# Two attention stages of a decoder kernel: head stacks laid out by on-chip transfers, and the last context block scored from both row halves

**Profiler page.** One profiled execution on the slowest core, in us unless ns is written; L12 is line 12 of the kernel. 1 busy time (PEld: TensorE's weight loads), 2 busy tenths in 40 slices (PEclk: granted clock), 3 DMA queues, 4 the chain that ended last, 5 costly groups with the idle time before them and its releaser, 6 DMA issues. The chain is left out here.

```text
span 2019.7 us, 36560 instructions
## 1 busy us (share of the span) xinstructions
PE 1960.6 (97%) x14461; PEld 990.5 (49%) x14461; DVE 1535.8 (76%) x2844; ACT 1403.1 (69%) x2523; POOL 99.0 (5%) x84
## 2 busy tenths in 40 slices
PE   7999999999999999999999999999999998999997
PEld 3555644444444444444444444444344444777755
DVE  6878899999999999999999961333788865444334
ACT  5974588888888888888888887332588873443321
POOL 0860000000000000000000000001100000000000
PEclk7999999999999999999999999999999999999999
DMA  4210000000000000000000000231000000000010
GB/s 146 84 53 0 1 2 2 2 1 2 1 1 2 2 1 2 2 1 2 2 1 2 2 1 2 76 121 50 1 1 1 1 1 0 1 1 1 17 29 29
DMA packets 24982, 32.57 MB, mean 16 GB/s; under 512 B 5935, under 2 KB 20303, under 8 KB 24558
## 3 DMA queue, kind: packets, MB, share of 16 engines
q1 hardware_dynamic: 23630, 28.17, 4.4%
q10 hardware_dynamic: 1184, 2.10, 0.3%
HBM read 29.61 MB, written 0.65 MB: 15 GB/s over the span
## 5 line engine op out<-in xcount | busy, mean ns | idle before, releaser
L1119 DVE TENSOR_REDUCE sb_max_partial<-ps_max_ps 128x1 f32<-128x512 f32 (+1 forms) x1664 | 977.2, 662 | 42.5 <-PE ps_max_ps L886 41.7
L1103 ACT ACTIVATE sb_probs<-ps_score_ps 128x512 f32<-128x512 f32 (+1 forms) x1632 | 874.4, 597 | 118.2 <-PE ps_score_ps L1024 71.7
L1024 PE MATMUL ps_score_ps<-sb_q_stack,sb_key_stack 64*128 64x512 f32 x1632 | 587.2, 444 | 3.9 <-ACT sb_probs L1103 3.4
L886 PE MATMUL ps_max_ps<-sb_key_stack,sb_q_stack 64*128 64x512 f32 (+1 forms) x1560 | 555.2, 437 | 0.0
L1013 PE MATMUL ps_acc_ps<-sb_probs,sb_val_ones 128*32 128x256 f32 x6528 | 465.0, 387 | 0.2 <-ACT sb_probs L1103 0.2
L1024 PEld LDWEIGHTS ps_score_ps<-sb_q_stack,sb_key_stack 64*128 64x128 f32 x1632 | 275.9, 184 | 321.4 <-ACT sb_probs L1103 257.6
L886 PEld LDWEIGHTS ps_max_ps<-sb_key_stack,sb_q_stack 64*128 64x128 f32 x1560 | 265.0, 184 | 9.7 <-DVE sb_max_partial L1119 7.4
L1013 PEld LDWEIGHTS ps_acc_ps<-sb_probs,sb_val_ones 128*32 128x32 f32 x6528 | 156.3, 108 | 207.5 <-issue 140.8
L1771 DVE TENSOR_REDUCE sb_s_max_partial<-ps_s_ps 128x1 f32<-128x512 f32 x256 | 158.5, 683 | 24.5 <-PE ps_s_ps L1617 24.4
L1758 ACT ACTIVATE sb_s_probs<-ps_s_ps 128x512 f32<-128x512 f32 x256 | 140.8, 597 | 30.8 <-PE ps_s_ps L1645 22.6
L1992 DVE TENSOR_SCALAR_CACHE_REDUCE sb_x_scores<-ps_x_score_ps 128x1024 f32<-128x1024 f32 (+1 forms) x56 | 62.0, 1110 | 69.4 <-PE ps_x_score_ps L1979 69.4
(11 more groups left out here) (310 smaller groups left out, 1869.0 us busy)
## 6 DMA issues: line engine op xcount, KB each, us to landing
sb_val<-c_rows SPq DMA_DIRECT2D x16, 512.0 KB, 3.7
sb_e_gate_rows<-e_gate_dram SPq DMA_DIRECT2D x15, 512.0 KB, 3.9
sb_e_w<-L_ffn_rW SPq DMA_DIRECT2D x30, 128.0 KB, 2.1
sb_e_w<-L_ffn_W_T SPq DMA_DIRECT2D x24, 128.0 KB, 2.1
sb_ctx_T<-ctx_T SPq DMA_DIRECT2D x1, 1664.0 KB, 10.1
sb_ctx_T<-ctx_T ACTq DMA_DIRECT2D x1, 1538.0 KB, 11.1
sb_x_T<-x_T SPq DMA_DIRECT2D x1, 512.0 KB, 3.9
sb_x_tok<-x ACTq DMA_DIRECT2D x1, 512.0 KB, 13.1
```

The costliest lines, as they stand in the source:

```text
L886: nc.tensor.matmul(bank((blk, u))[:, 0:n], queries, keys, start=True, stop=True).then_inc(tile_ready, 1)
L1024: nc.tensor.matmul(score_ps[:, e % 3, :], k.key_stack[rows(blk), c * P:(c + 1) * P], q_stack[rows(blk), blk // 2, j * HALF:(j + 1) * HALF] ...
L1103: nc.scalar.activation(probs[0:n, c % 3, j * HALF:(j + 1) * HALF], score_ps[0:n, e % 3, :], ACT.Exp).then_inc(exp_done, 1)
L1119: nc.vector.tensor_reduce(partial[:, blk % 2, h, r:r + 1], bank((blk, u))[:, 0:RANGES[r][1]], AX.X, ALU.max).then_inc(tile_used, 1)
```

**Timings so far.**

| what | value |
|---|---|
| median of 3 runs | 2021.26 us (2020.17 to 2021.42) |
| profiled execution, its own time | 2021.39 us |
| its span in the trace | 2019.7 us |
| TensorE, VectorE, ScalarE, GpSimd busy | 97%, 76%, 69%, 5% |
| mean granted TensorE clock | 0.987 |
| context attention, the exponentials (L1103) | 1632 of 597 ns mean, 874.4 us |
| self-attention, the exponentials (L1758) | 256 of 597 ns mean, 140.8 us |
| self-attention, the maxima (L1771) | 256 of 683 ns mean (its group holds a second form) |

**Computes.**

```python
# layer 0, context attention: 16 heads of 8 features; the 6404 context keys are shared by all heads
qh = (q @ w_q).reshape(B, L, 16, 8).transpose(0, 2, 1, 3)
k, v = kvp[..., :8], kvp[..., 8:]                     # kvp = c @ w_kv
attn_prob = softmax(einsum("bhid,bjd->bhij", qh, k) / np.sqrt(8), axis=-1)
out = einsum("bhij,bjd->bhid", attn_prob, v)          # then @ w_concat
# layer 1, self-attention: 16 heads of 8 features, keys of their own for each head
qkv = (x @ w_qkv + b_qkv).reshape(B, N, 3, 16, 8).transpose(2, 0, 3, 1, 4)
q = q + (q @ a_q) @ b_q * 2.0                         # v likewise
attn = softmax(einsum("bhnd,bhmd->bhnm", q, k) * 8 ** -0.5, axis=-1)
out = einsum("bhnm,bhmd->bhnd", attn, v)              # then @ w_proj + b_proj
```

**Modification.** Context attention: in the last block (15, rows 64 to 127), the second score of every chunk takes keys and queries from rows 0 to 63 instead. The keys stand in both halves already; the queries are copied down once by ScalarE, in block 1, into a buffer that only block 0 used, and the last shift is written there. The last block's scores rotate through five PSUM banks instead of three, and the weighing of values is issued two chunks at a time every four scores.

Self-attention: only pair 0 still goes through matmul, ScalarE and VectorE (4 products instead of 32). For the seven other pairs GpSimd splits the plain keys and queries once into high and low halves and fills the constant rows, and SyncE starts 16 transfers a pair (SBUF to SBUF, 8 partitions and 32 KB each), one pair after the other. The first max tile of each even block waits for its pair. Block 0's maxima run right behind the 4 products, with the mixed queries and the values made between them. In the first layer's mixer two semaphores are merged into others and two VectorE operations are linked.

```diff
+                if blk == NB - 1 and half == "B":
+                    to = q_first[TERMS:TERMS + 2, cols]
+                else:
+                    to = q_stack[lo:lo + 2, blk // 2, cols]
+                copy(to, bank((blk, half))[0:2, :]).then_inc(shift_ready[half], 1)
+            def lower_queries(act):
+                act.wait_ge(tile_used, TILES)
+                nc.scalar.copy(q_first[0:HALF_P, HALF:BLK], q_stack[rows(NB - 1), NT - 1, HALF:BLK].bitcast(F32))
...
+            LAST_BANKS = 5
+            def score_bank(blk, e):
+                if blk < NB - 1:
+                    return score_ps[:, e % 3, :]
+                i = e % LAST_BANKS
+                return score_ps[:, i, :] if i < 3 else max_ps[:, i - 1, :]
             def score(pe, blk, e):
                 c, j = divmod(e, JOBS)
                 if c == 0:
                     pe.wait_ge(shift_ready["AB"[j]], blk + 1)
-                if not (blk == 0 and e < 3):
-                    pe.wait_ge(exp_done, blk * EXPS + e - 2)
-                nc.tensor.matmul(score_ps[:, e % 3, :], k.key_stack[rows(blk), c * P:(c + 1) * P],
-                                 q_stack[rows(blk), blk // 2, j * HALF:(j + 1) * HALF], start=True,
-                                 stop=True).then_inc(score_ready, 1)
+                if blk < NB - 1 or e < 3:
+                    if not (blk == 0 and e < 3):
+                        pe.wait_ge(exp_done, blk * EXPS + e - 2)
+                elif e >= LAST_BANKS:
+                    pe.wait_ge(exp_done, blk * EXPS + e - LAST_BANKS + 1)
+                if blk == NB - 1 and j == 1:
+                    keys, queries = k.key_stack[0:HALF_P, c * P:(c + 1) * P], q_first[0:HALF_P, HALF:BLK]
+                else:
+                    keys = k.key_stack[rows(blk), c * P:(c + 1) * P]
+                    queries = q_stack[rows(blk), blk // 2, j * HALF:(j + 1) * HALF]
+                nc.tensor.matmul(score_bank(blk, e), keys, queries, start=True, stop=True).then_inc(score_ready, 1)
...
+                    elif blk == NB - 1:
+                        if e % 4 == 3 and e > 4:
+                            weigh(pe, blk, e // JOBS - 3)
+                            weigh(pe, blk, e // JOBS - 2)
...
+                if blk == NB - 1:
+                    weigh(pe, blk, NCH - 3)
...
+                        nc.scalar.activation(probs[0:n, c % 3, j * HALF:(j + 1) * HALF], score_bank(blk, e)[0:n, :],
...
+                    if blk == 1 and c == LOWERED_AT:
+                        lower_queries(act)
...
-            rep = k.sb("s_rep", [P, 2, H // 2, P], F32, tmp)
+            rep = k.sb("s_rep", [P, 2, P], F32, tmp)
+            highs = k.sb("s_highs", [P, 2, T], F32R, tmp)
...
-            MADE_IN = (0, 1, 2, 7)
+            MADE_IN = (7, 2, 5, 6)
...
-            PRODUCTS = 2 * H
-
-            FIRST_AT = {8 + (3 * u) // 2: u for u in range(TILES)}
...
+            def mix_queries(pe):
+                for h in range(2):
+                    ins = nc.tensor.matmul(plain_ps(0)[:, h * HALF:(h + 1) * HALF], mix[:, 0, :], plain[:, 0, h * HALF:(h + 1) * HALF],
+                                           start=True, stop=True)
+                ins.then_inc(raw_ready, 1)
+            def make_values(pe):
+                pe.wait_ge(mix_ready, 2)
+                pe.wait_ge(plain_ready, 3)
+                for t in range(NT):
+                    ins = nc.tensor.matmul(val_ps[:, t // 4, t % 4, :], plain[:, 2, t * P:(t + 1) * P], mix[:, 1, :],
+                                           start=True, stop=True)
+                ins.then_inc(val_ready, 1)
+            def part_halves(pool, i, first_done):
+                nc.gpsimd.tensor_copy(highs[:, i, :], plain[:, i, :]).then_inc(pool_done, 1)
+                pool.wait_ge(pool_done, first_done)
+                nc.gpsimd.tensor_tensor(plain[:, i, :].bitcast(F32R), plain[:, i, :], highs[:, i, :].bitcast(F32),
+                                        ALU.subtract).then_inc(pool_done, 1)
+            def fill_rows(pool, pair):
+                for i, (stack, lo, value) in enumerate(FILLS):
+                    pool.wait_ge(pool_done, Q_LOW + len(FILLS) * (pair - 1) + i)
+                    nc.gpsimd.memset(stack[lo:lo + HALF_P - TERMS, pair, :].bitcast(F32), value).then_inc(pool_done, 1)
+            def lay_pair(sp, pair):
+                if pair > 1:
+                    sp.wait_ge(stack_loaded, 16 * PAIRS_LOADED * (pair - 1))
+                for i, stack, low_at in ((1, key_stack, (1, 3)), (0, q_stack, (2, 3))):
+                    sp.wait_ge(pool_done, K_LOW if i else Q_LOW)
+                    for half in range(2):
+                        f0 = (pair + half * H // 2) * HD
+                        for j in range(4):
+                            lo = half * HALF_P + j * HD
+                            src = plain[f0:f0 + HD, i, :] if j in low_at else highs[f0:f0 + HD, i, :].bitcast(F32)
+                            sp.dma_start(stack[lo:lo + HD, pair, :].bitcast(F32), src).then_inc(stack_loaded, 16)
+            def pair_is_laid(pe, pair):
+                pe.wait_ge(stack_loaded, 16 * PAIRS_LOADED * pair)
+                pe.wait_ge(pool_done, Q_LOW + len(FILLS) * pair)
...
+                if u == 0 and blk > 0 and blk % 2 == 0:
+                    pair_is_laid(pe, blk // 2)
...
+                    pool.wait_ge(plain_ready, 1)
+                    pool.wait_ge(made, 2)
+                    part_halves(pool, 1, K_LOW - 1)
+                    pool.wait_ge(plain_ready, 4)
+                    part_halves(pool, 0, Q_LOW - 1)
+                    for pair in range(1, H // 2):
+                        fill_rows(pool, pair)
+                    pool.wait_ge(pool_done, ROWS_FILLED)
                     nc.gpsimd.tensor_tensor(k.x_tok[:], k.x_tok[:], b_proj[:].unsqueeze(1).to_broadcast([P, NT, D]), ALU.add).then_inc(pool_done, 1)
+                @block.sync
+                def _(sp):
+                    for pair in range(1, H // 2):
+                        lay_pair(sp, pair)
+                    sp.wait_ge(stack_loaded, 16 * PAIRS_LOADED * (H // 2 - 1))
...
+                    make_plain(1)
+                    make_plain(0)
+                    pe.wait_ge(rep_ready, 1)
+                    pe.wait_ge(plain_ready, 1)
                     pe.wait_ge(mix_ready, 2)
-                    pe.wait_ge(plain_ready, 3)
-                    for t in range(NT):
-                        ins = nc.tensor.matmul(val_ps[:, t // 4, t % 4, :], plain[:, 2, t * P:(t + 1) * P], mix[:, 1, :],
-                                               start=True, stop=True)
-                    ins.then_inc(val_ready, 1)
-                    pe.wait_ge(val_taken, 2)
+                    make_stack(pe, 0)
+                    make_stack(pe, 1)
                     pe.wait_ge(rep_ready, 2)
-                    for x in range(PRODUCTS):
-                        make_stack(pe, x)
-                        if x in FIRST_AT:
-                            if FIRST_AT[x] == 0:
-                                pe.wait_ge(halved, 4)
-                            issue(pe, (0, FIRST_AT[x]))
-                            if FIRST_AT[x] == FIRST_TURN:
-                                issue(pe, (0, "A"))
+                    pe.wait_ge(plain_ready, 2)
+                    make_stack(pe, 2)
+                    make_stack(pe, 3)
+                    make_plain(2)
                     pe.wait_ge(halved, PRODUCTS)
+                    for u in range(TILES):
+                        issue(pe, (0, u))
+                        if u == 1:
+                            mix_queries(pe)
+                        if u == 7:
+                            make_values(pe)
+                        if u == FIRST_TURN:
+                            issue(pe, (0, "A"))
                     for item in border(0)[0] + border(0)[1]:
                         issue(pe, item)
+                    pe.wait_ge(val_taken, 2)
...
+                    take_plain(0, 1)
+                    take_plain(1, 0)
+                    for x in range(PRODUCTS):
+                        high_half(act, x)
+                    take_plain(2, 2)
+                    act.wait_ge(raw_ready, 4)
+                    nc.scalar.activation(plain[:, 0, :], plain_ps(0), ACT.Identity, scale=float(HD) ** -0.5).then_inc(plain_ready, 1)
+                    nc.scalar.preload_act_table(ACT.Exp)
...
                         halve(dve, x)
-                        if x in FIRST_AT:
-                            maximum(dve, 0, FIRST_AT[x])
-                            if FIRST_AT[x] == TILES // 2 - 1:
-                                negate(dve, link, 0, "A")
-                    negate(dve, link, 0, "B")
-                    for blk in range(1, NB):
+                    for blk in range(NB):
```

(64 more changed lines are left out.)

**Predicted.** VectorE was taken to bound the stack stage, and ScalarE, kept waiting by scores on three banks and one row half, the last context block: 2021.3 - 25.5 - 10 = 1985.8 us, predicted as 1986, range 1980 to 1995.

**Outcome.** Change in run time: -1.7%.

The changed kernel takes 1986.42 us (1985.45 to 1987.95, 4 runs) against 2021.34 us before in the same rounds: the ratio is 0.9828, 95% interval 0.9816 to 0.984. The profiled execution took 1986.66 us, with a span of 1984.9 us and a mean granted clock of 0.985.

What follows compares the result with a forecast made beforehand.

Steps and rivals of the forecast that it cites:

- The stack stage, 25.5 us forecast: Self-attention's stack stage: 28 remainders and the ScalarE copies before them leave the path; scores start near 1435.5, 25.5 us saved.
- VectorE sets the pace there: Stack stage before the change: VectorE's 32 remainders of about 0.8 us and block 0's 16 maxima at 0.69 us limit it.
- about 3 us for that: Stack stage: block 0's maxima stop about 3 us for the mixed queries, which borrow two of their banks.
- Its walk through the stage: Stack stage worked forward: plain queries at 1414.9, copies and remainders end near 1418.7, maxima start at 1419, scores near 1435.5.
- Off the path, as forecast: Self-attention's pair transfers: 512 KB in 16 transfers should fit in two blocks' time, about 25 us a pair.
- a landing time, 2.1 us for 128 KB: Pair transfers: 128 KB landed in 2.1 us, taken as the sign that a pair's 512 KB fits in about 25 us.
- The rival, that small transfers take over 31 us a pair: Self-attention's 8-partition transfers run far below full-width rate; seven waits of 6 us, about 2030 us; chance of slower 0.04.
- The last context block, 10 us forecast: Context attention's last block: two row halves and five banks leave ScalarE near its limit, 57 us instead of 67.
- ScalarE's pace: Last context block: ScalarE's own limit is 0.55 us for each of 102 exponentials, given as 57 us.
- The comparison with an ordinary block: Last context block is slower though it has less work: 15 exponentials in 10 us, an ordinary block 18.

**Why the prediction came out where it did.**

**The main cause.** The kernel went from 2021.34 to 1986.42 us for two reasons. The stage that lays out the head stacks of self-attention went from 54.22 to 28.34 us, and the last block of the context attention from 69.07 to 59.11 us. With the context attention put back as it was, and the new stack stage alone, the kernel took 1997.38 us, so the two add up to within 1 us. The predicted time, 1986 us, was met, and that closely by luck: two small things that it left out nearly cancel, 1.6 us lost in the first two blocks of self-attention and 1 us that differs from run to run at the start of the kernel.

**The stack stage, 25.5 us forecast, 25.9 measured.** That VectorE sets the pace there was right. Of the gain, 19.5 us lie behind the first product, counted from its weight load: from there to the second score the trace has 41.47 us before (1419.59 to 1461.06) and 21.99 us after (1402.45 to 1424.44; the first matmul itself is recorded at 1402.88, which would make it 19.9 us). That fits the 28 remainders of 0.80 us, 22.4 us, less the 2.47 us in which the maxima stand still for the mixed queries; the forecast had about 3 us for that. The other 6.4 us (6.0 by the matmul) lie ahead of the first product, which comes 6.35 instead of 12.75 us after the stage's first instruction. The step that missed is the account of what was taken off the path: the prediction named only the remainders and the ScalarE copies before them. Its walk through the stage started the products once the plain queries were there, and so held this part of the gain without naming it. It belongs to the values, which used to be made and copied ahead of the products: with the values alone moved back there, the kernel took 1992.18 us and the stage 34.26 us, 5.9 us more.

**The transfers.** Off the path, as forecast. The price was read from the wrong thing, though: the forecast took a landing time, 2.1 us for 128 KB, which makes 8.4 us for a pair's 512 KB, while the queue's starts set the pace. Each of a pair's 16 transfers occupies the queue for 0.62 us and the next starts 0.67 us after it; a pair takes 12.4 us of the 25 us that two blocks last. The rival, that small transfers take over 31 us a pair, was off by more than a factor of two.

**The last context block, 10 us forecast, 9.96 measured.** Right in the difference, and in naming the row halves together with the banks: without the second row half the block lasts 66.59 us, with both halves but three banks and the former order of weighing 65.41 us, with both halves and five banks in the former order 61.23 us. Single traces of the same block differ by up to 1.6 us (69.07 and 70.64 us with the context attention of the kernel before). The order of the weighing, worth the last 2.1 us, the forecast did not name. Both levels were put 2 us too low (57 instead of 67 us, where the trace has 59.11 and 69.07), and that these errors cancel in the difference is luck. The term that missed is ScalarE's pace: 102 exponentials at 0.55 us are 56.1 us and not 57, and the changed block takes 0.58 us for each, though five in a row took 2.61 us, 0.52 each, in the kernel before. The comparison with an ordinary block was too steep as well: 18 against 15 exponentials in 10 us counts those that the windows cut, where whole blocks took 63.9 us and the last one 69.07.

ScalarE doesn't come to its own limit: it is busy for 44.19 of 50 us, against 39.63 before, and what it still waits for is mostly the weighing (5.2 us in 56 us), which gives its buffers back. Why the halves help is seen in TensorE's timeline: before, three scores follow each other on one half; in the changed kernel two run side by side:

```profile
1213.26 0.95 PE L1024 MATMUL ps_score_ps<-sb_q_stack,sb_key_stack 64*128 64x512 f32 x3
...
1219.88 0.50 PE L1049 MATMUL ps_max_ps<-sb_q_stack,sb_key_stack 64*128 64x512 f32 x1
1219.88 0.49 PE L1049 MATMUL ps_score_ps<-sb_q_first,sb_key_stack 64*128 64x512 f32 x1
1220.22 0.39 PE L1049 MATMUL ps_score_ps<-sb_q_stack,sb_key_stack 64*128 64x512 f32 x1
1220.24 0.49 PE L1049 MATMUL ps_score_ps<-sb_q_first,sb_key_stack 64*128 64x512 f32 x1
```

Four scores are made from 1219.88 to 1220.73, 0.85 us; before, three took 0.95 us. The banks had to come with it: with two halves, going from three to five banks shortened the block from 65.41 to 61.23 us, and with three, TensorE's weight loads waited 8.7 us in 56 us for an exponential to free a bank. The Trainium skill's page "TensorEngine Tiling (Array Packing)", section "Gotcha 1: PSUM Pressure", says that row tiles, parts of the array that work on rows of their own, raise the pressure on PSUM, as each writes a bank of its own. This case agrees.

**What the prediction left out.** It has no term for the blocks behind the stack stage. The first two of them got longer: from the second score to the copy of block 1's sums the changed kernel takes 28.30 us, before 26.72. GpSimd fills constant rows during that time, and four of VectorE's small casts take 0.61, 1.01, 0.80 and 0.59 us instead of 0.17. With the rows filled by transfers from a constant instead, the casts are back at 0.17 us and the stretch at 26.69 us. TensorE's clock takes part: it was at its lower level for about 6.8 us around the first scores in the changed kernel, after TensorE had been idle for 2.4 us behind VectorE's late maxima, and for about 3.4 us both before the change and with the rows filled by transfers. In the kernel with five banks and one row half, which has all the memsets, TensorE was idle as long, but the clock was low for 3.4 us only; there the stretch took 27.29 us. So, by this one trace, about 0.6 of the 1.6 us come with the held casts alone, and 1.0 us with the longer low clock and one cast that was held longer (1.01 instead of 0.35 us). How those two share it, and why the clock stayed low longer, is open. The kernel as a whole was not measurably faster without the memsets (1987.27 us).

**What to carry to other kernels.**

When a prologue is limited by one elementwise engine, count how often it repeats the same work in another place, do it once, and let transfers make the copies; then move everything that the first consumer doesn't need behind it, which was worth 5.9 of 25.9 us here. Before pricing many small transfers, look at how fast their queue starts them, not at how fast one lands. For a stage in which two engines wait for each other in turn, price a faster producer and more room between them together: here they gave 3.7 us (halves alone), 2.5 us (banks and order alone) and 10 us (all), in single traces that differ by up to 1.6 us for the same code.

**What the runs showed of the hardware.**

A GpSimd memset of 32 rows of 1024 fp32, 0.95 us long, holds up a VectorE cast of 128x4 from SBUF to SBUF until it ends: the cast took up to 1.01 us instead of 0.17 and ended within 0.03 us of the memset, and with the memsets gone every cast took 0.17 us. The small reduction just ahead of it, from SBUF to SBUF as well, took its 0.16 us in the middle of the same memset. VectorE's maxima, which read PSUM, did not grow: eight in a row took 4.87 us beside the memsets and 4.87 us without them. The Trainium skill's "GPSIMD Engine Reference", section "1. Specifications", says that GpSimd's SBUF interface is shared with VectorE, with contention when VectorE runs in a two-port mode or has two SBUF inputs. The maxima and the reduction agree with it; the casts do if they ran in a two-port mode, which no trace here shows. The subtraction behind each cast, with two SBUF inputs, starts as one memset ends and the next begins, and shows no delay (0.162 to 0.166 us).

A transfer of 8 partitions and 32 KB between two places in SBUF occupied its issuing queue for 0.62 us, and the next started 0.67 us after it. 112 of them kept SyncE's queue at work from 1408 to 1496 us. No cost to the other engines is seen: the stretch from the copy of block 1's sums to that of block 15's, in whose first 43 us the last of them ran, took 177.91 us with them and 177.85 us before.
